# Attention on one core: who squares the pixels, where the feature norms' roots lie, and where TensorE waits for the scores

**Profile.** The page is one execution under the profiler, slowest core; times in us unless marked ns, Lnnn a source line. Parts: engine busy times, 40 slices in busy tenths (PEclk is TensorE's granted clock), DMA queues, the critical chain, the costliest instruction groups (busy, mean ns, idle before and its releaser), DMA issues. The chain is left out here.

```text
span 5427.1 us, 123217 instructions
## 1 busy us (share of the span) xinstructions
PE 4660.7 (86%) x42958; PEld 3444.7 (63%) x42958; DVE 4221.2 (78%) x6145; ACT 3931.0 (72%) x11506; POOL 2403.2 (44%) x2162
## 2 busy tenths in 40 slices
PE   5799898998998898989999889995888888888886
PEld 3566566665665666656666566664777777777775
DVE  3588888888788877888788878875777777777777
ACT  2677777777777776777777677774787888787875
POOL 3333333333333333333333333334666666666664
PEclk7899999999999999999999999997999999999998
DMA  4688888887887787878788787857777777777775
GB/s 132 107 154 156 146 150 151 150 152 143 150 152 146 149 148 142 154 144 151 145 150 151 142 157 145 153 100 145 182 188 185 186 188 187 186 187 188 186 187 146
DMA packets 1278129, 848.80 MB, mean 156 GB/s; under 512 B 1207855, under 2 KB 1208857, under 8 KB 1276976
## 3 DMA queue, kind: packets, MB, share of 16 engines
q1 hardware_dynamic: 1277584, 841.91, 77.0%
HBM read 518.11 MB, written 320.95 MB: 155 GB/s over the span
## 5 line engine op out<-in xcount | busy, mean ns | idle before, releaser
L595 ACT ACTIVATE c_xhat<-c_pa 64x252 f32<-64x252 f32 (+1 forms) x3456 | 1387.2, 401 | 569.0 <-PE c_pa L497 538.3
L474 POOL TENSOR_TENSOR c_toep<-c_toep,c_minus 56x2352 f32<-56x2352 f32 x192 | 790.2, 4116 | 2268.8 <-DMA c_toep<-khat 2268.8
L527 PE MATMUL c_pd<-c_prodT,c_inv 128*112 128x448 f32 x3072 | 1381.1, 573 | 128.2 <-DVE c_prodT L714 128.1
L610 ACT ACTIVATE c_prod<-c_pb,c_scale_of 128x224 f32<-128x224 f32 (+1 forms) x2304 | 889.9, 447 | 389.2 <-PE c_pb L514 373.9
L497 PE MATMUL c_pa<-c_fwd,s_x 114*64 114x168 f32 x12288 | 1119.9, 314 | 29.4 <-DMA s_x<-c_below 26.6
L514 PE MATMUL c_pb<-c_toep,c_xhat 120*64 120x112 f32 x16128 | 1003.9, 263 | 145.9 <-ACT c_xhat L595 113.7
L514 PEld LDWEIGHTS c_pb<-c_toep,c_xhat 120*64 120x64 f32 x16128 | 856.1, 138 | 417.6 <-issue 403.7
L497 PEld LDWEIGHTS c_pa<-c_fwd,s_x 114*64 114x64 f32 x12288 | 823.9, 138 | 303.1 <-issue 275.1
L527 PEld LDWEIGHTS c_pd<-c_prodT,c_inv 128*112 128x112 f32 x3072 | 491.3, 180 | 601.3 <-issue 545.6
L1080 PE MATMUL t_psum<-t_xT,t_weights 112*112 112x192 f32 x3584 | 782.2, 347 | 1.5 <-DVE t_E L1387 1.5
L726 DVE TENSOR_TENSOR s_x<-c_pd,s_x 112x448 f32<-112x448 f32 x768 | 478.3, 623 | 364.7 <-PE c_pd L527 352.1
(11 more groups left out here) (139 smaller groups left out, 4672.5 us busy)
## 6 DMA issues: line engine op xcount, KB each, us to landing
c_toep<-khat SPq DMA_DIRECT2D x192, 882.0 KB
s_x<-in_x SPq DMA_DIRECT2D x192, 784.0 KB, 5.9
x<-s_x SPq DMA_DIRECT2D x192, 784.0 KB, 11.1
t_x<-x SPq DMA_DIRECT2D x128, 672.0 KB, 5.4
out<-t_x SPq DMA_DIRECT2D x128, 672.0 KB, 5.5
t_x<-x SPq DMA_DIRECT2D x128, 504.0 KB, 4.4
out<-t_x SPq DMA_DIRECT2D x128, 504.0 KB, 5.5
c_toep<-khat SPq DMA_DIRECT2D x192, 147.0 KB
```

The source lines that it names most:

```text
L474: nc.gpsimd.tensor_tensor(lower[:, :, :, 0], upper[:, :, :, 1], minus[0:W].rearrange("p (u v) -> p u v", u=1).broadcast_to([W, U, W]), ALU ...
L527: mm = pe.matmul(pd[0:KP, k % 2, 0:VP // 2 * HB], inv[:, 2 * vh + r, :], prodT[:, VP // 2 * part:VP // 2 * part + VP // 2, vh + r, :], sta ...
L595: ins = nc.scalar.activation(dst, src, ACT.Copy)
L610: ins = nc.scalar.activation(dst, src, ACT.Copy, scale=scale_of[:, s:s + 1])
```

**Starting point.**

| what | before |
|---|---|
| median of three runs, us | 5435.21 |
| time of the profiled execution, us | 5428.86 |
| its span, us | 5427.1 |
| TensorE matmuls busy, of the span | 4660.7 us, 86% |
| VectorE busy, of the span | 4221.2 us, 78% |
| ScalarE busy, of the span | 3931.0 us, 72% |
| GpSimd busy, of the span | 2403.2 us, 44% |
| in 1000 us of the attention stage (from 4300): TensorE, VectorE, ScalarE, GpSimd busy, us | 834.8, 752.9, 798.0, 676.7 |
| there, share of the DMA engines and rate | 0.78, 186 GB/s |

**Computes.**

```python
def _rms(x, g):                       # x over its channels, for every pixel or feature column
    n = jnp.sqrt(jnp.sum(x * x, axis=1, keepdims=True))
    return x / jnp.maximum(n, 1e-12) * g * sqrt(channels)

q = Wq @ _rms(q_ft); k = Wk @ _rms(k_ft); v_sum = (Wv @ _rms(v_map)).sum(axis=3)
s_k = q . k * SCALE;  s_m = q . mem_k * SCALE
mx = max(s_k.max, s_m.max); e = exp(s - mx); Z = e_m.sum + rep * e_k.sum
out = (e_m @ mem_v + e_k @ v_sum) / Z
row_ft, col_ft = x.mean(axis=3), x.mean(axis=2)
y = x + Wr1 @ row_attn[:, :, :, None] + Wr2 @ col_attn[:, :, None, :]
```

**Modification.** Three things change. The squares of units 2, 5, 8, 10 and 12 of the fourteen are taken by VectorE out of `xT`, at three places of its step, after ScalarE has copied the unit; ScalarE's root of the pixel norms waits for them. The root of the feature norms is written back to PSUM (`chain`) and VectorE's reciprocal reads it there. And TensorE's wait for the normalised exponentials (`e_norm`) at lap 9 stands directly ahead of their transposes, behind that lap's unit of the map.

```diff
+    DVE_UNITS = (2, 5, 8, 10, 12)
...
                     for lap in range(UNITS):
-                        if lap == T_LAP and attend:
-                            wait(pe, "e_norm", i + 1)
                         if lap == 0 and attend:
                             picked(i)
...
                         if lap == T_LAP and attend:
+                            wait(pe, "e_norm", i + 1)
                             for h in range(HEADS):
                                 mm = pe.transpose(chain[0:KEYS, 0, 2 * HALF * h:2 * HALF * h + 2 * HALF], E[:, h, :], eye[:])
...
-                    nc.scalar.activation(xT[:, (j + 1) % 2, UB * u:UB * u + UB, :].rearrange("p b c -> p (b c)"),
-                                         pturn[0:PX, bank(j, u), 0:UB * C], ACT.Copy)
+                    copy = nc.scalar.activation(xT[:, (j + 1) % 2, UB * u:UB * u + UB, :].rearrange("p b c -> p (b c)"),
+                                                pturn[0:PX, bank(j, u), 0:UB * C], ACT.Copy)
+                    if u in DVE_UNITS:
+                        copy.then_inc(S["turned"], 1)
+                        return
...
                     def norms(N, g):
                         wait(act, "turned", N * UNITS + UNITS // 2 * (g + 1))
+                        wait(act, "squared", N * len(DVE_UNITS) + sum(u < UNITS // 2 * (g + 1) for u in DVE_UNITS))
...
-                        nc.scalar.activation(fn[:], chain[0:HID, 0, 0:2 * W], ACT.Sqrt, bias=tiny[0:HID, 0:1]).then_inc(S["fn_sqrt"], 1)
+                        nc.scalar.activation(chain[0:HID, 0, 0:2 * W], chain[0:HID, 0, 0:2 * W], ACT.Sqrt, bias=tiny[0:HID, 0:1]).then_inc(S["fn_sqrt"], 1)
...
+                    def pixel_squares(*units):
+
+                        for u in units if turn else ():
+                            count = (n + 1) * len(DVE_UNITS) + DVE_UNITS.index(u)
+                            wait(dve, "turned", n * UNITS + UNITS + u + 1)
+                            wait(dve, "n_sqrt", 2 * n + 1 + u // (UNITS // 2))
+                            wait(dve, "squared", count)
+                            for r in range(UB):
+                                block = xT[:, (j + 1) % 2, UB * u + r, :]
+                                ins = nc.vector.scalar_tensor_tensor(gathered[:, r], block, 1.0, block, ALU.mult, ALU.mult,
+                                                                     accum_out=n2[:, UB * u + r:UB * u + r + 1])
+                            ins.then_inc(S["squared"], 1)
...
                     if late:
                         add(late_slot, 1, i - 1)
+                    pixel_squares(2)
                     if attend:
                         wait(dve, "fn_sqrt", i + 1)
-                        nc.vector.reciprocal(fn[:], fn[:]).then_inc(S["fn_inv"], 1)
+                        nc.vector.reciprocal(fn[:], chain[0:HID, 0, 0:2 * W]).then_inc(S["fn_inv"], 1)
...
                     if late:
                         add(late_slot, 2, i - 1)
+                    pixel_squares(5)
...
                     if turn:
                         weigh_half(n + 1, 0)
+                    pixel_squares(8, 10, 12)
```

More of the change, by code:

```diff
@@ L887, in attention @@
             stat_made wc_mm wc_made
-            fetched xn_made turn_mm turned n_sqrt n_inv weighted sums_mm sums_copied picked v_ready plain col_ready
+            fetched xn_made turn_mm turned squared n_sqrt n_inv weighted sums_mm sums_copied picked v_ready plain col_ready
             f_made fsq_made fn_mm fn_sqrt fn_inv qk_mm qk_made s_mm mx_made s_sub e_made z_k z_m z_made z_inv
```

**Forecast.** The engines would need over 1 us an image less, but SyncE's store-and-load queue then sets the pace with 0.4 us an image of slack; counting 0.3 us, 64 x 0.3 is 19 us, so 5416 us, range 5396 to 5438.

**Effect.** Run time went up by 0.72%.

The changed kernel takes 5482.34 us, the median of seven runs (5465.42 to 5496.04); the kernel before took 5440.78 us in the same number of runs. The ratio is 1.0072, 95% interval 1.0060 to 1.0084: slower, by 41.6 us or 0.65 us for each of the 64 images. The forecast was 5416 us with a range up to 5438 us.

What follows compares the result with a forecast made beforehand.

Steps and rivals of the forecast that it cites:

- short waits on the way to the scores: VectorE, attention stage: squares of units 2 and 5 take up short waits before the scores and the sums of exponentials.
- VectorE's squares about 0.35 us each: VectorE, attention stage: ten added operations of 192 elements, about 0.35 us each, 3.5 us an image, scaled from 0.557 us.
- TensorE's wait for the exponentials: TensorE does a map unit during the 1.8 us wait; transposes start some 1.5 us earlier, output terms about 1.2 us.
- hid six squares: VectorE, attention stage: six of the ten squares stand where it waits 4.3 us an image for the terms, hidden.
- the store queue set the pace: SyncE's queue of stores and loads, attention stage: only slack 0.4 us an image, 26 us in all; gain 0.3 us an image.
- The way that it named to a slower kernel: VectorE gets full, squares take 0.5 us, scores and later sums delayed 0.3 us an image net: 5450 us; slower 0.15.

**Why the prediction was wrong.**

The main cause: VectorE squares pixel unit 2 (two operations on 192 elements) between an addition and the making of the keys, and there they are mostly blocked by GpSimd's addition of columns. They took 0.88 and 0.56 us on average, 0.74 us more than the 0.35 us each that they take unblocked. With unit 2 alone changed to an operation of one SBUF input (the maximum of the same 192 elements, so that its norms are wrong) the kernel went from a ratio of 1.0072 to 0.9988 to the kernel before, a difference of 0.0084 or about 46 us, 0.71 us for each of 64 images. With the same squares only moved behind the keys it went to 0.9996.

The blocked time and the loss have the same size, but one is not simply added to the other. TensorE's idle time was 4.3 us an image before and after; its matmuls took 22.4 us an image in place of 21.6. What changed is where it idles: it waited 2.6 us an image in one piece for the keys, and right behind this wait its granted clock fell to the level of 1.2 GHz. In 1000 us it was at that level for 174 us, against 92 before. That the loss goes by the clock is read from these rows; no run held the clock and changed the rest. And the mean clock alone does not set the time: with all squares on ScalarE it was 0.92 and the time nearly that of before (1.0005), TensorE's matmuls 22.1 us an image and its idle time 4.1.

The Trainium skill, in its page "SBUF — State Buffer", section "Who interferes with whom", says that a VectorE instruction with two SBUF inputs contends with a GpSimd instruction that reads SBUF, and that one with at most one such input (outside its two-port modes) does not. The trace agrees: squares of two inputs took up to 1.30 us, reductions of one input at most 0.36 us.

Point by point:

- The forecast let the squares of units 2 and 5 take up short waits on the way to the scores, and so put the delay of the scores at nothing. This is the step that failed most. VectorE waited for the feature norms' root 2.8 us in 1000 before, under 0.1 us an image. Ahead of the keys there was no wait to take up, so unit 2's 1.44 us went into their delay: TensorE waited 2.6 us an image for them instead of 1.1, and its next matmuls slowed from 418 to 517 ns and from 273 to 360 ns.
- It gave VectorE's squares about 0.35 us each. The unblocked size was right (median 349 ns), the term was not: the mean is 499 ns, 1.44 us for unit 2 where 0.7 us was counted. It was scaled from an operation of 392 elements that was never blocked (551 to 564 ns), and the overlap with GpSimd was left out. The profile before had the warning: VectorE's copy of 8 elements a partition took 1156 ns on average, with a shortest of 158, and its weights of 28 elements 390, with a shortest of 173.
- It had TensorE's wait for the exponentials, now one unit of the map later, start their transposes 1.5 us and the output terms 1.2 us earlier. With all squares on ScalarE, the later wait and the feature norms' roots in PSUM made no difference (1.0005), since TensorE then waited for ScalarE's copy of the transposes, 82.1 us of 1000 in place of 16.5. With five units' squares off ScalarE that wait is 23.9 us. With maxima of one input, which aren't blocked, in the place of all ten squares the kernel was 0.31% or about 17 us faster than before; what of this the later wait gives was not separated.
- It hid six squares where VectorE waited for the terms. Right: with units 8, 10 and 12 alone on VectorE the ratio is 0.9988. With unit 2 made an operation of one input these six were still blocked (the two most blocked took 0.62 and 0.68 us on average), and the ratio is 0.9988 too.
- It then let the store queue set the pace, so that little could be gained. Not in the changed kernel, where the queue waited 133 us of 1000 for VectorE's sums. In the kernels with the six late squares alone, with unit 2 moved and with the ten maxima it waited 8 to 17 us, and with unit 2 alone made an operation of one input 78 us; none of the four was more than 0.31% faster than before. The bound itself was not tested.
- The way that it named to a slower kernel, at 5450 us, was a full VectorE with squares of 0.5 us each and a delay of the scores and later sums of 0.3 us an image. The size of the squares was right (499 ns), and so was that they delay the scores; the loss was about twice as large, 0.65 us an image. (0.3 us for each of 64 images is 19 us, 5454 and not 5450 us.) The full VectorE was not the cause: one with VectorE busy 88% of the time was as fast as before. A kernel with squares of units 2 and 5 alone left VectorE 4.5 us of waiting an image and was 0.98% slower. There TensorE waited only 1.0 us an image for the keys, and most falls of its clock came behind another wait, for ScalarE's copy of the transposes, so the account above does not cover it; its cause stays open.

**What to carry to other kernels.**

Work that moves to VectorE has two prices: its time unblocked, and what it takes when a GpSimd operation runs beside it. Compare the shortest and the mean time of VectorE operations with two SBUF inputs, and look at what GpSimd does in the very place of the new ones. Place them behind the result that other engines wait for, not ahead of it: a move of two operations by six places was worth 0.8% here. VectorE's busy share told nothing of it, and neither did the blocked time as such: with units 8, 10 and 12 alone, its weights of 28 elements took 779 ns in place of 390, four times an image, and nothing was lost. Look at TensorE's busy time for each image as well as at its waits; the loss here is in the first. And a wait moved on one engine gains only what the engine that answers next can keep up with.

**What the runs showed of the hardware.**

- A square whose two inputs are one and the same SBUF tensor is blocked as well: 0.35 us alone, 0.97 us on average when it began during GpSimd's addition of columns, at most 1.30 us.
- The blocking goes both ways. GpSimd's normalisation, 704 ns at its shortest, took up to 1510 ns in the changed kernel and 801 on average; with one-input reductions in place of the squares 719. It cost no time here, since TensorE waited 0.4 us in 1000 for its chunks.
- TensorE's idle time costs more than itself where it lies in one long piece. In the 1000 us of the kernel before the granted clock fell to the level of 1.2 GHz 26 times, 21 of them right behind the wait for the exponentials (1.8 us an image), and the mean clock was 0.95. In the changed kernel 24 of 35 such falls came right behind the wait for the keys (2.6 us an image), at a mean clock of 0.91. With all squares on ScalarE all 31 came right behind the wait for ScalarE's copy (2.1 us), at 0.92. In the two kernels whose longest such wait was 1.4 to 1.5 us an image (units 8, 10 and 12 alone, and unit 2 behind the keys; the wait is for the squares of the features), the mean clock was 0.98.
- The matmuls behind the wait show it. At a wait for the keys of 2.6 us an image the scores' matmul took 517 ns, at 1.9 us 461 ns, at 1.6 us 449 ns and at 1.1 us or less 418 to 425 ns.
